# Perceiver of two layers on eight cores: rows laid by ScalarE, outputs in slices, softmax in halves, and gate tiles placed between the scan's blocks of scores

## The chip, the cores and the metric

One Trainium2 chip, all eight cores, one launch. The metric is the device time in microseconds of the slowest core, as the median of several runs. Each core has TensorE (matrix products, from SBUF into the eight banks of PSUM), VectorE, ScalarE, GpSimd and SyncE (here the DMA issuer); the engines run side by side and wait for each other on semaphores that the kernel sets by hand.

## The reference

Two batch elements, each of 128 rows of width 512 (`x`), attend to 2048 context rows of width 384. Six sublayers follow one another, each added to the residual `x`, each on a layer norm of it:

```python
x = x + xattn0(norm(x), ctx)    # 8 heads of 64 over 2048 keys, softmax, output product, bias
x = x + gla(norm(x))            # gated linear attention: 16 heads, keys 16, values 32
x = x + chosen(norm(x))         # sigmoid gate picks 64 of the 128 rows, 16-head attention among them
x = x + xattn1(norm(x), ctx)    # one head of 512 over 2048 keys, softmax
x = x + attn1(norm(x))          # 16 heads, score = dot^2 / (|q|^2 + |k|^2 - 2 dot + eps), causal, softmax
x = x + experts(norm(x))        # 16 experts of 128, sigmoid gates
```

In `gla` the scan is computed in a closed form: with `acum` the running sum of the logarithms of the gates, queries and keys are scaled by exponentials of differences of `acum`, in four blocks of 32 time steps; the masked scores (`gprob_t`) weigh the values; the result is normalised per head over its 32 values and multiplied by `gate * sigmoid(gate)`.

## The kernel before, in words

Cores 0 to 3 take the first batch element, 4 to 7 the second. Every core does the first four sublayers for all 128 rows; from the fifth on it computes queries, experts and output only for its own 32 rows. Everything is float32; products marked hi and lo are split in two fp32r parts and cost three fp32r products. A plain fp32 product shows as two records of TensorE in the profile.

There is no planner: each engine has its program written out by hand in its block (`@block.sync`, `gpsimd`, `scalar`, `vector`, `tensor`), runs it in order, and waits with `wait_ge` on counting semaphores. `link` makes an engine wait for its own last instruction, where the next reads what it wrote. PSUM is one tensor `PS` of eight banks of 512 columns; tables at the top name the bank of each result (`ROW_BANKS`, `SCAN_BANKS`, `GATE_BANKS`, ...). `stay_warm(n, bank)` is n products of the identity with itself whose result nobody reads.

- **Rows.** The residual of a sublayer is built in PSUM: `rows_into(i)` multiplies the identity by `X` (two fp32 products of 256 columns, one for each half of the row, each into its bank) and opens the accumulation; `add_product` adds the sublayer's output product on top and signals `rows_ps`. VectorE takes the moments (`moments`), ScalarE the inverse root (`inverse_root`), VectorE writes `XN` (`normed`), TensorE turns it. Rows 1 are those behind the first attention, rows 2 behind the scan, 3 behind the chosen attention, 4 behind the second cross attention, 5 behind the own attention.
- **First output product.** Heads go in pairs. Behind the last head's scores TensorE weighs chunks 0 and 1 of the last pair, then `output_product(range(3))` with `rows_into(1)` ahead of it, then turns `rinv`, weighs chunks 2 and 3 and adds the last slice.
- **Scan.** VectorE makes `dq` and the four `k_dec` from `acum`, ScalarE takes their exponentials; VectorE multiplies `q_dec`, spreads it over eight heads (`q_masked`, one instruction of 2048 columns), multiplies the four `k_dec`, centres the values `gv`, and masks each block of scores into `gprob_t`. TensorE: value product, gate tiles 0 and 1 (each four products of 128 columns), the four blocks of scores (each two products of 256 columns), `rows_into` half 1, the sixteen weighings, gate tile 2, `variance(0)`, gate tile 3, `variance(1)`, `rows_into` half 0, the output product in two pairs of slices. ScalarE: exponential of gate tiles 0 and 1, sigmoid, two squares, exponential of tile 2, `inverse_deviation(0)`, exponential of tile 3, sigmoid, `inverse_deviation(1)`.
- **Chosen attention.** The selection matrix `f_sel` is written twice by VectorE (L1068), multiplies `XN`; the softmax goes in two halves of four head pairs; TensorE turns the probabilities, weighs, turns `f_o` and multiplies by `fw_o`.
- **Context output.** Chunks of 512 keys are weighed one by one into banks 4 to 7 and added with their weights into `c_o` (`add_chunk`); `c_o` is turned in three slices, copied at once (`c_ot`) and multiplied by `cw_v`.
- **Own attention.** Into bank 2 TensorE sums the denominator: `dist_eps`, the squares of the queries, -2 times the dot, the squares of the keys; bank 7 holds the dot alone. ScalarE squares the dot and inverts the denominator by `Ln` and `Exp`, two halves; softmax on VectorE and ScalarE; the four tiles of probabilities are turned and copied (`a_pt`) in one piece, then weighed with `a_v`.

## Time and profile before

| what | value |
|---|---|
| runs | 260.49, 260.62, 260.76 us; median 260.62 |
| profiled execution | 260.49 us, span 258.8 us (slowest core 0; the others 257.5 to 258.5) |
| busy share of the span | TensorE 96%, its weight loads 78%, VectorE 51%, ScalarE 44%, GpSimd 12% |
| granted TensorE clock, mean | 1.000 on seven cores, 0.999 on one |
| HBM read | 35.24 MB, 136 GB/s over the span |

The span reaches from the first to the last instruction of a core; the device time holds some 1.7 us around it. "Busy" of TensorE counts the warm products too, and says nothing of whether something waits for it; the chain of waits, followed back from the last instruction, does. In the timeline a row is a group of like instructions in a row: its start, the time from its first start to its last end, the engine, the line, the tiles. The line of nearly every product is that of the helper `mm` (L1243) or `turn` (L1268), so the tiles tell them apart.

### The profile page before, as it was taken

The numbers are of one execution on the slowest core, as the hardware profiler recorded it, in microseconds if no ns is written. First come the engines' busy times: TensorE is split into PE (matmuls) and PEld (weight loads), VectorE is DVE, ScalarE is ACT, GpSimd is POOL, SyncE is SP. The second block draws the span as 40 slices with busy tenths as digits, with TensorE's granted clock in tenths as the row PEclk, the third lists the DMA queues.
The fourth block names the chain that finished last, engine by engine and source line by source line (L and its number), as shares of the span: only waits on it lengthen the run. The fifth ranks groups of instructions, "written<-read, shape, count | busy, mean of one in ns | idle before, by whom it ended". The sixth has DMA issues, their size and how long they took to land.

```text
span 258.8 us, 4395 instructions; the slowest of 8 cores (257.5 to 258.8 us)
## 1 busy us (share of the span) xinstructions
PE 247.9 (96%) x1773; PEld 201.2 (78%) x1773; DVE 133.1 (51%) x270; ACT 114.1 (44%) x260; POOL 32.2 (12%) x41
## 2 busy tenths in 40 slices
PE   7999999999999999999999989799999999999996
PEld 7778889888887788888878858766698898695662
DVE  0469264646066686767506693636303461527422
ACT  1168456356352777666624428723422420125210
POOL 1000600000000000000732200095311000100000
PEclk9999999999999999999999999999999999999999
DMA  5994700000000400497799870350039599998000
GB/s 133 290 288 38 238 0 4 1 0 0 3 0 0 162 3 0 110 266 276 205 291 232 318 251 9 73 213 0 3 109 339 169 300 292 259 306 303 3 3 11
DMA packets 24035, 35.58 MB, mean 137 GB/s; under 512 B 4208, under 2 KB 10432, under 8 KB 24016
## 3 DMA queue, kind: packets, MB, share of 16 engines
q1 hardware_dynamic: 23584, 34.52, 43.5%
q10 hardware_dynamic: 432, 0.79, 1.0%
q8 instruction: 14, 0.23, 0.4%
q14 instruction: 5, 0.04, 0.1%
HBM read 35.24 MB, written 0.07 MB: 136 GB/s over the span
## 4 chain that ended last, share of the span: by engine, by line
PE 80%; DVE 10%; ACT 3%; DMA 3%; issue 3%; SPq 0%; DVEq 0%; ACTq 0%
PE PS L1243 66%; PE PS L1268 11%; DMA ctx_in<-in_ctx 3%; PE PS L1827 3%; DVE bn L852 1%; DVE gprob_t L1031 1%; DVE XN L860 1%; DVE negmax L904 0%; ACT rstd L583 0%; DVE f_o L1106 0%; DVE mv L854 0%; DVE k_dec L1018 0%; DVE k_dec L1007 0%; DVE xn_own L860 0%; ACT rstd L584 0%
## 5 line engine op out<-in xcount | busy, mean ns | idle before, releaser
L868 DVE TENSOR_TENSOR kst<-PS,kst 64x512 fp32r<-64x512 f32 x32 | 22.0, 688 | 23.4 <-ACT kst L573 22.8
L573 ACT ACTIVATE kst<-PS 64x512 fp32r<-64x512 f32 x32 | 18.9, 592 | 13.2 <-PE PS L1243 12.7
L620 ACT ACTIVATE probs<-PS,negmax 128x512 f32<-128x512 f32 x32 | 21.6, 686 | 4.7 <-DVE negmax L907 4.7
L1243 PE MATMUL PS<-ident 128*128 128x128 f32 x132 | 20.3, 302 | 1.6 <-POOL ident L506 1.6
L1243 PEld LDWEIGHTS PS<-ident 128*128 128x128 f32 x132 | 18.3, 213 | 3.4 <-issue 1.6
L904 DVE TENSOR_REDUCE negmax<-PS 128x1 f32<-128x1024 f32 x16 | 19.2, 1219 | 2.0 <-PE PS L1243 2.0
L1243 PE MATMUL PS<-wkv_hi,ct_hi 128*128 128x512 f32 x48 | 19.1, 397 | 0.0
L1243 PE MATMUL PS<-wkv_lo,ct_hi 128*128 128x512 f32 x48 | 18.7, 390 | 0.0
L1243 PE MATMUL PS<-wkv_hi,ct_lo 128*128 128x512 f32 x48 | 18.7, 390 | 0.0
L1243 PE MATMUL PS<-ct_hi,wkv_hi 128*128 128x512 f32 x48 | 18.0, 396 | 0.3 <-DVE wkv_lo L868 0.2
L1243 PE MATMUL PS<-ct_lo,wkv_hi 128*128 128x512 f32 x48 | 17.9, 394 | 0.0
L1268 PE MATMUL PS<-ident,probs 128*128 128x128 f32 x128 | 17.7, 272 | 0.0
L1243 PE MATMUL PS<-ct_hi,wkv_lo 128*128 128x512 f32 x48 | 17.7, 390 | 0.0
L1268 PEld LDWEIGHTS PS<-ident,probs 128*128 128x128 f32 x128 | 15.3, 140 | 3.1 <-ACT probs L620 0.2
L551 POOL TENSOR_TENSOR cx_lo<-cx,cx_hi 128x1536 fp32r<-128x1536 f32 x4 | 13.7, 3438 | 30.2 <-ACT cx_hi L573 30.2
L914 DVE COPY probs_t<-PS 128x512 f32<-128x512 f32 x16 | 10.9, 687 | 9.7 <-PE PS L1268 9.7
L1243 PE MATMUL PS<-probs_t,vx 128*64 128x128 f32 x256 | 15.7, 276 | 0.0
L573 ACT ACTIVATE vx<-PS 128x512 f32<-128x512 f32 x14 | 8.4, 601 | 15.7 <-PE PS L1243 15.7
L1243 PEld LDWEIGHTS PS<-probs_t,vx 128*64 128x64 f32 x256 | 13.8, 137 | 1.5 <-issue 1.5
L1243 PE MATMUL PS<-kst,q_hi 128*128 128x512 f32 x32 | 14.3, 447 | 0.4 <-ACT probs L620 0.4
L537 POOL CAST gwv_hi<-gwv 128x512 fp32r<-128x512 f32 x4 | 2.4, 609 | 91.6 <-DMA gwo<-in_L_attn_Wo 91.6
L573 ACT ACTIVATE probs_t<-PS 128x512 f32<-128x512 f32 x16 | 9.5, 601 | 8.2 <-PE PS L1268 8.2
(315 smaller groups left out, 488.1 us busy)
## 6 DMA issues: line engine op xcount, KB each, us to landing
e_val<-in_L_ffn_values SPq DMA_DIRECT2D x4, 1024.0 KB, 12.4
cx<-in_ctx SPq DMA_DIRECT2D x2, 1536.0 KB, 10.6
ctx_in<-in_ctx SPq DMA_DIRECT2D x3, 768.0 KB, 8.5
wq_x<-in_L_xattn_Wq SPq DMA_DIRECT2D x1, 1024.0 KB, 13.3
wo_x<-in_L_xattn_Wo SPq DMA_DIRECT2D x1, 1024.0 KB, 6.6
gwv<-in_L_attn_Wv SPq DMA_DIRECT2D x1, 1024.0 KB, 7.7
gwg<-in_L_attn_Wg SPq DMA_DIRECT2D x1, 1024.0 KB, 13.6
gwo<-in_L_attn_Wo SPq DMA_DIRECT2D x1, 1024.0 KB, 15.6
```

The source lines that it names most:

```text
L551: pool.tensor_tensor(cx_lo[:, here, :], cx[:, here, :], cx_hi[:, here, :].bitcast(F32), ALU.subtract).then_inc(cxlo_done, 1)
L573: return act.activation(out_ap, in_ap, ACT.Copy, scale=scale)
L620: act.activation(probs[:, j, :], PS[:, j, :], ACT.Exp, bias=negmax[:, n:n + 1], accum_out=sums[:, n, j:j + 1]).then_inc(exp_done, 1)
L852: ins = dve.bn_stats(bn[0:rows, c, :], PS[0:rows, ROW_BANKS[i][c], 0:W])
L860: dve.tensor_scalar(xn[:, half], PS[0:rows, ROW_BANKS[i][c], 0:W], mv[0:rows, 0:1], rstd[0:rows, :], ALU.subtract, ALU.mult).then_inc(xn_r ...
L868: return dve.tensor_tensor(out_ap, full, high.bitcast(F32), ALU.subtract)
L904: ins = dve.tensor_reduce(negmax2[:, n, i:i + 1], PS[:, 2 * i:2 * i + 2, :], AX.XY, ALU.max, negate=True)
L914: dve.tensor_copy(probs_t[n % 3][:, j, :], PS[:, TURN_BANKS[(NCH * n + j) % len(TURN_BANKS)], :]).then_inc(pt_dve, 1)
L1031: dve.tensor_tensor(gprob_t[0:n, :, t], PS[0:n, SCAN_BANKS[i], :].rearrange("p (h t) -> p h t", t=BLK), upto[0:n, t].unsqueeze(1).to_broad ...
L1243: return pe.matmul(bank_ap, lhsT, rhs, start=first, stop=last)
L1268: return pe.transpose(out_ap, in_ap, ident[0:n, 0:n])
L1827: ins = pe.matmul(PS[tile(g, OWN), bank, 0:width], lhsT(g, k), rhs(g, k), start=k == 0, stop=k == slices - 1)
```

## The change

Six places are edited.

- Rows 1, 2 and 4 are no longer brought into PSUM by TensorE. A short fp32r product of whatever lies in `ct_hi` (or `cx_hi`) opens the accumulation (`open_rows`), ScalarE then writes `X` over it (`lay_rows`), and the output product waits for `laid_done`. The openings stand: for rows 1 ahead of the last pair's weighing of chunk 0, for rows 2 behind the blocks of scores, for rows 4 ahead of the last chunk's weighing. Rows 3 and 5 stay.
- In the scan `q_masked` is written in four pieces (two halves of time, two groups of heads), the first two ahead of `k_dec` 0, the others ahead of `k_dec` 2. Gate tile 1 goes behind block 0 of the scores, tile 2 behind block 2; tile 3 takes tile 2's place behind the weighings.
- `f_sel` is written in one instruction.
- In the chosen attention `sum_inverse(0)` goes ahead of the copy `f_pt`, and one `stay_warm` ahead of the `fw_o` product goes.
- `c_o`'s last addition, its turns, copies and products go slice by slice.
- In the own attention the dot goes once through TensorE; VectorE copies it (`a_dot`) and adds it to the denominator. The turned probabilities are copied and weighed in halves, the first copy by ScalarE; `a_v` is added between the two halves of the normalisation.

```diff
+COT_BANKS = (5, 6, 0)
+        a_dot = at("a_dot", PREG + 36864, [P, KD, P])
...
@@ -578,6 +581,10 @@
+def lay_rows(i, c, count):
+    act.wait_ge(opened_ps, count)
+    copy(PS[:, ROW_BANKS[i][c], 0:W], X[:, HALVES[c]]).then_inc(laid_done, 1)
+
@@ -655,6 +662,8 @@
     take_turned(n, 2)
+lay_rows(1, 0, 1)
+lay_rows(1, 1, 2)
 take_rinv(HEAD_PAIRS - 1)
@@ -708,9 +717,12 @@
 gate_sigmoid(0)
+act.wait_ge(x_done, 2)
+lay_rows(2, 1, 3)
+gate_exp(2, GU2_PS)
 square_weighed(0)
 square_weighed(1)
-gate_exp(2, GU2_PS)
+lay_rows(2, 0, 4)
 inverse_deviation(0)
@@ -783,8 +795,12 @@
 take_chunk_hi(3)
-act.wait_ge(cot_ps, 1)
-copy(c_ot[:, :, :], by_tile(5, KC)).then_inc(cot_done, 1)
+act.wait_ge(bias_added, 2)
+lay_rows(4, 0, 5)
+lay_rows(4, 1, 6)
+for d in range(KC):
+    act.wait_ge(cot_ps, d + 1)
+    copy(c_ot[:, d, :], PS[:, COT_BANKS[d], 0:P]).then_inc(cot_done, 1)
@@ -793,16 +809,18 @@
 act.activation(a_k2[:, :, :], a_kt[:, :, :], ACT.Square).then_inc(a_act, 1)
-act.wait_ge(a_ps, ADOT_PS)
-act.activation(a_d2[:, :, :], by_tile(7, KD), ACT.Square, scale=-0.5).then_inc(a_act, 1)
-act.wait_ge(a_ps, ADEN_PS)
-for pair in PAIRS_OF_TILES:
-    link(act.activation(a_inv[:, pair, :], by_tile(2, KD)[:, pair, :], ACT.Ln))
+act.wait_ge(a_dve, ADOT_DONE)
+act.activation(a_d2[:, :, :], a_dot[:, :, :], ACT.Square, scale=-0.5).then_inc(a_act, 1)
+for i, pair in enumerate(PAIRS_OF_TILES):
+    act.wait_ge(aden_done, i + 1)
+    link(act.activation(a_inv[:, pair, :], a_inv[:, pair, :], ACT.Ln))
     act.activation(a_inv[:, pair, :], a_inv[:, pair, :], ACT.Exp, scale=-1.0).then_inc(ainv_done, 1)
...
                    accum_out=a_sum[:, m:m + 1]).then_inc(aexp_done, 1)
+act.wait_ge(a_ps, APT0_PS)
+copy(a_pt[:, 0:2, :], by_tile(0, 2)).then_inc(a_act, 1)
 act.wait_ge(esel_in, 16)
@@ -1009,10 +1027,14 @@
 link(dve.tensor_tensor(q_dec[:, :], PS[:, 4, 0:GF * P], dq[:, :], ALU.mult))
-dve.tensor_tensor(q_masked[:, :, :], q_dec[:, :].unsqueeze(1).to_broadcast([P, HPF, GF * P]),
-                  head16[:, :].unsqueeze(2).to_broadcast([P, HPF, GF * P]), ALU.mult).then_inc(qmask_done, 1)
 dve.wait_ge(g_act, KSC_DONE)
 for i in range(NBLK):
+    if i % 2 == 0:
+        for f in range(GF):
+            cols = slice(f * P + BLK * i, f * P + BLK * (i + 2))
+            dve.tensor_tensor(q_masked[:, :, cols], q_dec[:, cols].unsqueeze(1).to_broadcast([P, HPF, 2 * BLK]),
+                              head16[:, :].unsqueeze(2).to_broadcast([P, HPF, 2 * BLK]), ALU.mult
+                              ).then_inc(qmask_done, 1)
     n = BLK * (i + 1)
@@ -1064,11 +1086,9 @@
                               ALU.is_equal, ALU.mult, accum_out=rank_eq[:, 0:1]))
-for i in range(2):
-    dve.tensor_scalar(f_sel[:, i, :], iota_key[:, 0:CAP], rank_gt[:, 0:1], rank_eq[:, 0:1], ALU.subtract,
-                      ALU.is_equal).then_inc(sel_done, 1)
-
-dve.wait_ge(sel_done, 2)
+dve.tensor_scalar(f_sel[:, :, :], iota_key[:, 0:CAP].unsqueeze(1).to_broadcast([P, 2, CAP]), rank_gt[:, 0:1],
+                  rank_eq[:, 0:1], ALU.subtract, ALU.is_equal).then_inc(sel_done, 1)
+dve.wait_ge(sel_done, 1)
 dve.tensor_scalar(f_gate[:, :, :], f_sel[:, :, :], gsel[:, 0:1], None, ALU.mult).then_inc(f_dve, 1)
@@ -1110,10 +1130,11 @@
 shifted(1, 3)
+dve.wait_ge(fexp_done, 1)
+sum_inverse(0)
 dve.wait_ge(ft_ps, 1)
...
 dve.wait_ge(fexp_done, 2)
-sum_inverse(0)
 sum_inverse(1)
@@ -1167,7 +1188,10 @@
 link(add_chunk(2))
-add_chunk(3).then_inc(co_done, 1)
+dve.wait_ge(co_ps, NCH)
+for d in range(KC):
+    dve.scalar_tensor_tensor(c_o[:, tile_cols(d)], PS[:, 4 + NCH - 1, tile_cols(d)], c_weight[:, NCH - 1:NCH],
+                             c_o[:, tile_cols(d)], ALU.mult, ALU.add).then_inc(co_done, 1)
@@ -1190,6 +1214,13 @@
+dve.wait_ge(a_ps, ADOT_PS)
+dve.tensor_copy(a_dot[:, :, :], by_tile(7, KD)).then_inc(a_dve, 1)
+dve.wait_ge(a_dve, ADOT_DONE)
+dve.wait_ge(a_ps, ADEN_PS)
+for pair in PAIRS_OF_TILES:
+    dve.tensor_tensor(a_inv[:, pair, :], by_tile(2, KD)[:, pair, :], a_dot[:, pair, :], ALU.add
+                      ).then_inc(aden_done, 1)
 for i, pair in enumerate(PAIRS_OF_TILES):
@@ -1201,10 +1232,11 @@
                       ALU.mult).then_inc(ap_done, 1)
-dve.wait_ge(a_ps, AV_PS)
-dve.tensor_tensor(a_v[:, :], PS[:, 5, :], a_bv[:, :], ALU.add).then_inc(a_dve, 1)
-dve.wait_ge(a_ps, APT_PS)
-dve.tensor_copy(a_pt[:, :, :], by_tile(0, KD)).then_inc(a_dve, 1)
+    if i == 0:
+        dve.wait_ge(a_ps, AV_PS)
+        dve.tensor_tensor(a_v[:, :], PS[:, 5, :], a_bv[:, :], ALU.add).then_inc(a_dve, 1)
+dve.wait_ge(a_ps, APT1_PS)
+dve.tensor_copy(a_pt[:, 2:4, :], by_tile(2, 2)).then_inc(a_dve, 1)
 dve.wait_ge(a_ps, AO_PS)
@@ -1417,12 +1449,14 @@
+def open_rows(i, c, spare=ct_hi):
+
+    mm(PS[:, ROW_BANKS[i][c], 0:W], spare[:, 0, 0:P], spare[:, 0, 0:W], True, False).then_inc(opened_ps, 1)
+
...
         pe.wait_ge(wo_in, 16)
-        pe.wait_ge(bias_added, 1)
-        pe.wait_ge(exp_done, NCH * (XH - 1) + 3)
-        rows_into(1)
+        pe.wait_ge(laid_done, 2)
     pe.wait_ge(ot_done, slices[-1] + 1)
@@ -1440,6 +1474,9 @@
     pair = n // 2
+    if n == XH - 1:
+        open_rows(1, 0)
+        open_rows(1, 1)
     if n % 2:
@@ -1499,12 +1536,11 @@
 gate_tile(0)
-gate_tile(1).then_inc(g_ps, 1)
 pe.wait_ge(x_done, 2)
-pe.wait_ge(qmask_done, 1)
 pe.wait_ge(g_act, KSC_DONE)
...
     n = BLK * (i + 1)
+    pe.wait_ge(qmask_done, GF * (i // 2 + 1))
     pe.wait_ge(kdec_done, i + 1)
@@ -1513,10 +1549,14 @@
     ins.then_inc(gs_ps, 1)
+    if i == 0:
+        gate_tile(1).then_inc(g_ps, 1)
+    if i == 2:
+        gate_tile(2).then_inc(g_ps, 1)
 pe.wait_ge(gpt_done, NBLK - 2)
-pe.wait_ge(x_done, 2)
-rows_into(2, (1,))
+open_rows(2, 1)
 pe.wait_ge(gpt_done, NBLK)
+open_rows(2, 0)
@@ -1531,13 +1571,12 @@
-gate_tile(2).then_inc(g_ps, 1)
+gate_tile(3).then_inc(g_ps, 1)
 pe.wait_ge(own_ready, 4)
 variance(0)
-gate_tile(3).then_inc(g_ps, 1)
 variance(1)
-rows_into(2, (0,))
+pe.wait_ge(laid_done, 4)
 pe.wait_ge(gy_done, 1)
@@ -1547,7 +1586,7 @@
 stay_warm(4, 7)
-pe.wait_ge(sel_done, 2)
+pe.wait_ge(sel_done, 1)
 for half, bank in ((0, 5), (1, 2)):
@@ -1634,7 +1673,6 @@
 turn_chosen_output(1, 2)
-stay_warm(1, 5)
 pe.wait_ge(fwo_in, 16)
@@ -1721,17 +1759,26 @@
 weigh_chunk(2)
+pe.wait_ge(cpt_dve, NCH)
+open_rows(4, 0, cx_hi)
+open_rows(4, 1, cx_hi)
 weigh_chunk(3)
-pe.wait_ge(bias_added, 2)
-rows_into(4)
-pe.wait_ge(co_done, 1)
-for d in range(KC):
-    ins = turn(PS[:, 5, tile(d)], c_o[:, tile(d)])
-ins.then_inc(cot_ps, 1)
-stay_warm(1, 4)
+def turn_context_output(d):
+    pe.wait_ge(co_done, d + 1)
+    turn(PS[:, COT_BANKS[d], 0:P], c_o[:, tile(d)]).then_inc(cot_ps, 1)
+
+def add_context_output(d):
+    pe.wait_ge(cot_done, d + 1)
+    add_product(4, lambda d: c_ot[:, d, :], cw_v, (d,), KC - 1)
+
+turn_context_output(0)
+turn_context_output(1)
 pe.wait_ge(cwv_in, 16)
-pe.wait_ge(cot_done, 1)
-add_product(4, lambda d: c_ot[:, d, :], cw_v, range(KC), KC - 1)
+pe.wait_ge(laid_done, 6)
+add_context_output(0)
+turn_context_output(2)
+add_context_output(1)
+add_context_output(2)
@@ -1773,8 +1820,6 @@
 ins.then_inc(a_ps, 1)
-for m in range(KD):
-    mm(PS[:, 2, tile(m)], query(a_qm, m), a_kt[:, m, :], False, False)
 pe.wait_ge(a_act, AK2_DONE)
@@ -1784,19 +1829,30 @@
 pe.wait_ge(esel_in, 16)
-stay_warm(2, 1)
-for m in range(KD):
-    pe.wait_ge(ap_done, m // 2 + 1)
-    ins = turn(PS[:, 0, tile(m)], a_p[:, m, :])
-ins.then_inc(a_ps, 1)
 for k in range(KD):
...
 ins.then_inc(e_ps, 1)
-stay_warm(2, 3)
-pe.wait_ge(a_dve, APT_DONE)
-for m in range(KD):
-    ins = mm(PS[:, 1, tile(m)], a_v[:, tile(m)], a_pt[:, m, :], True, True)
-ins.then_inc(a_ps, 1)
+
+def turn_own_probs(half, bank):
+    pe.wait_ge(ap_done, half + 1)
+    for m in range(2):
+        ins = turn(PS[:, bank, tile(m)], a_p[:, 2 * half + m, :])
+    ins.then_inc(a_ps, 1)
+
+def weigh_own(half):
+    for m in (2 * half, 2 * half + 1):
+        ins = mm(PS[:, 1, tile(m)], a_v[:, tile(m)], a_pt[:, m, :], True, True)
+    return ins
+
+turn_own_probs(0, 0)
+stay_warm(2, 1)
+pe.wait_ge(a_dve, AV_DONE)
+pe.wait_ge(a_act, APT0_DONE)
+weigh_own(0)
+turn_own_probs(1, 2)
+stay_warm(1, 3)
+pe.wait_ge(a_dve, APT1_DONE)
+weigh_own(1).then_inc(a_ps, 1)
 pe.wait_ge(awo_in, 16)
```

## Rows read from the trace of the kernel before

**Rows 1.** The chain that ended last, shares of the span (page).
```profile
PE 80%; DVE 10%; ACT 3%; DMA 3%; issue 3%; SPq 0%; DVEq 0%; ACTq 0%
```

**Rows 2.** Timeline, first output product: start us, us, engine, line, tiles, count.
```profile
128.79 1.13 PE L1243 MATMUL PS<-X,ident 128*128 128x256 f32 x4
...
132.66 0.28 ACT L573 ACTIVATE rinv_b<-PS 128x128 f32<-128x128 f32 x1 [5.33 <-PE PS L1268]
```

**Rows 3.** Timeline of the scan.
```profile
147.56 2.29 DVE L1012 TENSOR_TENSOR q_masked<-q_dec,head 128x2048 f32<-128x2048 f32 x1
...
147.83 1.95 PE L1243 MATMUL PS<-XT,gwg 128*128 128x128 f32 x16
...
149.77 1.02 DVE L1018 TENSOR_TENSOR k_dec<-k_dec,k_sc 128x64 f32<-128x64 f32 x4
...
150.13 3.93 PE L1243 MATMUL PS<-q_masked,k_dec 128*32 128x256 f32 x16 [0.36 <-DVE k_dec L1018]
...
152.25 2.55 DVE L1031 TENSOR_TENSOR gprob_t<-PS,upto 32x512 f32<-32x512 f32 x4
...
154.85 1.08 PE L1243 MATMUL PS<-gprob_t,gv 128*32 128x128 f32 x32 [0.35 <-DVE gprob_t L1031]
...
157.49 0.47 ACT L705 ACTIVATE grs<-PS,ln_eps 128x256 f32<-128x256 f32 x1
```

**Rows 4.** Timeline at the token selection.
```profile
166.79 0.54 DVE L1068 TENSOR_SCALAR f_sel<-iota_key,rank_gt,rank_eq 128x64 f32<-128x64 f32 x2
...
167.36 0.29 DVE L1072 TENSOR_SCALAR f_gate<-f_sel,gsel 128x128 f32<-128x128 f32 x1
```

**Rows 5.** Timeline of the chosen attention's end.
```profile
177.65 0.42 DVE L1114 COPY f_pt<-PS 128x256 f32<-128x256 f32 x1 [0.50 <-PE PS L1268]
...
177.99 0.41 DVE L1096 TENSOR_REDUCE f_sum<-f_p 128x4 f32<-128x256 f32 x1
...
179.31 1.21 DVE L1106 TENSOR_TENSOR f_o<-PS,f_rinv 64x128 f32<-64x128 f32 x4
...
180.84 0.49 PE L1243 MATMUL PS<-ident 128*128 128x128 f32 x2
...
181.26 1.95 PE L1243 MATMUL PS<-fw_o,f_ot 128*64 128x256 f32 x16
```

**Rows 6.** Timeline of the context output.
```profile
214.94 1.02 PE L1243 MATMUL PS<-X,ident 128*128 128x256 f32 x4
...
215.21 0.62 DVE L1149 SCALAR_TENSOR_TENSOR c_o<-PS,c_weight,c_o 128x384 f32<-128x384 f32 x1 [1.53 <-PE PS L1243]
...
216.47 0.49 ACT L573 ACTIVATE c_ot<-PS 128x384 f32<-128x384 f32 x1 [4.90 <-PE PS L1268]
...
217.10 2.83 PE L1243 MATMUL PS<-cw_v,c_ot 128*128 128x256 f32 x12 [0.45 <-ACT c_ot L573]
```

**Rows 7.** Timeline of the own attention.
```profile
230.22 1.95 PE L1243 MATMUL PS<-a_kt,a_qm 128*128 128x128 f32 x16
...
232.01 1.02 PE L1243 MATMUL PS<-a_k,head_sum 128*128 128x512 f32 x2
...
233.07 0.38 ACT L800 ACTIVATE a_inv<-PS 128x256 f32<-128x256 f32 x1 [1.16 <-PE PS L1243]
...
239.41 1.11 PE L1243 MATMUL PS<-a_pt,a_v 128*128 128x128 f32 x8
...
240.56 0.56 ACT L573 ACTIVATE a_ot<-PS 32x128 f32<-32x128 f32 x2 [1.31 <-PE PS L1243]
```

**Rows 8.** The chain, fp32r products of 384 columns: start us, us, what.
```profile
205.27 2.33 PE PS L1243 x12
```

**Rows 9.** Timeline, VectorE instructions of 128 columns that read PSUM.
```profile
154.71 0.60 DVE L1038 SCALAR_TENSOR_TENSOR guo<-PS,g_bg,gsig 128x128 f32<-128x128 f32 x2
```

**Rows 10.** Timeline, TensorE's longest wait behind the start.
```profile
165.67 0.32 PE L1268 MATMUL PS<-ident,gsel 128*128 128x128 f32 x1 [0.86 <-ACT gsel L732]
```

**Rows 11.** Granted TensorE clock in 40 slices, in tenths, on the page.
```profile
PEclk9999999999999999999999999999999999999999
```

More of the change, by code:

```diff
@@ L346, in perceiver_program @@
         rows_ps, v_late = sem("rows_ps"), sem("v_late")
+        opened_ps, laid_done = sem("opened_ps"), sem("laid_done")
         g_ps = sem("g_ps")
@@ L356, in perceiver_program @@
             sem(n) for n in ("kdec_done", "qmask_done", "gzero", "gs_ps", "gpt_done", "go_ps"))
-        gsig_done, gsq_done, guo_done, gvar_ps, grs_done, gy_done = (
-            sem(n) for n in ("gsig_done", "gsq_done", "guo_done", "gvar_ps", "grs_done", "gy_done"))
-        z_done, ez_done, gsel_done, grow_ps, sel_done = (
-            sem(n) for n in ("z_done", "ez_done", "gsel_done", "grow_ps", "sel_done"))
+        gsig_done, gsq_done, gvar_ps, grs_done, gy_done = (
+            sem(n) for n in ("gsig_done", "gsq_done", "gvar_ps", "grs_done", "gy_done"))
+        z_done, gsel_done, grow_ps, sel_done = (sem(n) for n in ("z_done", "gsel_done", "grow_ps", "sel_done"))
         f_ps = sem("f_ps")
@@ L385, in perceiver_program @@
         a_ps = sem("a_ps")
-        AXT_PS, AQP_PS, AQ_PS, AK_PS, ADOT_PS, ADEN_PS, AV_PS, APT_PS, AO_PS, AOP0_PS, AOP1_PS = range(1, 12)
+        AXT_PS, AQP_PS, AQ_PS, AK_PS, ADOT_PS, ADEN_PS, AV_PS, APT0_PS, APT1_PS, AO_PS, AOP0_PS, AOP1_PS = range(1, 13)
         a_act = sem("a_act")
-        AQM2_DONE, AK2_DONE, AD2_DONE = range(1, 4)
+        AQM2_DONE, AK2_DONE, AD2_DONE, APT0_DONE = range(1, 5)
+        aden_done = sem("aden_done")
         aexp_done, aot_act, aot_dve = sem("aexp_done"), sem("aot_act"), sem("aot_dve")
         a_dve = sem("a_dve")
-        AXT_DONE, AQP_DONE, AQM_DONE, AK_DONE, AV_DONE, APT_DONE, AOP_DONE = range(1, 8)
+        AXT_DONE, AQP_DONE, AQM_DONE, AK_DONE, ADOT_DONE, AV_DONE, APT1_DONE, AOP_DONE = range(1, 9)
         ainv_done, amax_done, ap_done = (sem(n) for n in ("ainv_done", "amax_done", "ap_done"))
```

## The prediction

> **What bounds the kernel now.** I read the chain of waits first: TensorE holds 80% of it, VectorE 10%, ScalarE 3%, and one DMA wait at the start 3% [rows 1]. So a microsecond is won where TensorE does less while nothing else is late, or where one of the short serial hand-overs (normalisation, gates, softmax) loses an instruction. Then I read the timeline of the stretches that the diff touches, since each has its own limit: in the first output product TensorE is the limit [rows 2]; in the scan it is VectorE, whose row is gapless from 147.56 to 154.80 while TensorE stands 0.36 us before the scores and 0.35 us before the weighing [rows 3]; in the token selection, the chosen attention and the two last attentions the three engines hand over to each other [rows 4 to 7].
>
> A TensorE group ends about 0.16 us after its successor may start: 230.22 + 1.95 = 232.17 against a next start at 232.01 [rows 7]. So 16 records of 128 columns occupy 1.79 us, one gate tile (8 records) 0.89, and the four products of 128 columns in the attention 0.89.
>
> **First output product: -0.62.** `rows_into(1)` (four records, 1.13 - 0.16 = 0.97) goes. The same four take 1.02 at 214.94 [rows 6]; the 0.11 more is the start after the narrow `probs_t,vx` tiles, which the product's first record now pays. Gain 0.86. Two opening products of 256 fp32r columns come in ahead of the last weighing: 12 of 384 columns take 2.33 [rows 8], 0.19 each with the end counted, so 0.11 to 0.13 for 256; 0.24 for both. ScalarE lays the rows: two copies of 256 columns, about 0.38 each by the nearest row (a 256-column read of PSUM [rows 7]; bounds 0.28 to 0.63, since no row shows a write to PSUM by ScalarE). It idles 5.33 us before 132.66, so from 127.33 [rows 2], and would be done at 128.1, at the upper bound 128.6; TensorE asks at 128.79 + 0.24 = 129.03. Hidden. All behind it moves up by 0.62 (bounds 0.45 and 0.75).
>
> **Scan: +1.09.** The step that speaks against the change. All times are those of before.
> VectorE: `q_masked` was one instruction, 2.21 from its start to the next. Now it is four of 512 columns; four such take (154.71 - 152.25) = 2.46 [rows 3]. So 0.25 more in all, and two of the four stand ahead of the first `k_dec`: that one ends at 147.56 + 1.23 + 0.22 = 149.00, and block 0 of the scores can start 0.14 later (as 150.13 behind 149.77 + 0.22), at 149.15 instead of 150.13.
> TensorE: gate tile 0 ends at 148.72. Then block 0 (0.95), gate tile 1 (0.89), blocks 1 and 2 (1.9), gate tile 2 (0.89), block 3 (0.86), and about 0.1 at each of the three changes of tile width that the order adds. The blocks by the 16 records from 150.13 that last 3.93 - 0.16. Sum: 149.15 + 5.49 + 0.3 = 154.9 for the end of block 3, where it was 153.9.
> The last `gprob_t` now waits for that block, 0.15 to 0.2 behind it: start 155.07 (was 154.10), end 155.76 (was 154.80). Before, VectorE had been the late one and all four blocks were waiting for it; the gate tile put ahead of block 3 is what turns this round. The opening product for bank 1 stands behind the same wait, 0.12 more. The weighing starts at 155.94 instead of 154.85: +1.09.
> Nothing gives it back. Behind the weighing there was one gate tile ahead of `variance(0)`, and there is one now (3 for 2). The gate tile that used to stand between the two variances is gone, but there TensorE waited for `grs` of ScalarE. ScalarE's order from 157.49 on stays: two `grs`, the exponential of tile 3, two sigmoid steps, two `grs`. Its two new copies fall in its idle stretches. Bounds: +0.5 if the score blocks run closer, +1.4 if each change of width costs 0.2.
>
> **Token selection: -0.16.** Two `f_sel` of 64 columns (0.54 in all) become one of 128. The nearest row is `f_gate`, 128 columns, 0.29; a 64-column `f_sel` is itself 0.31, since it reads two per-row numbers, so I take 0.38. Bounds 0.29 and 0.54, -0.25 to 0 [rows 4].
>
> **Chosen attention: -0.60.** `sum_inverse(0)` (0.41 and 0.18, with hand-overs 0.66) moves in front of the `f_pt` copy, where VectorE stood 0.50 waiting [rows 5]. The copy is late by 0.07, the weighing with it. `f_o` no longer waits for two inversions but for the first weighed half: 179.03 for 179.31, -0.28. Then the two warm records of 180.84 go. They fell into the stretch in which ScalarE copied the second half of `f_ot`, but the first two slices of the product need only the first half: the product starts 0.3 behind the last turn, as other changes of tile width do here, at 180.66 instead of 181.26, and reaches slice 2 at 181.36, when the second `f_ot` (180.94) is there. Bounds -0.28 (the product still waits) and -0.65.
>
> **Context output: -0.31.** `rows_into(4)` was hidden: TensorE had it done when `c_o` came at 215.83 [rows 6]. The two openings in front of the last weighing are not: +0.24. The final addition goes in three pieces of 128 columns; such a piece has the start-to-start time 0.26 and length 0.34 of `guo` [rows 9]. The first piece ends at 215.21 + 0.24 + 0.34 = 215.79 (all of it before: 215.83). From `c_o` to the copy it was 0.64 with three turns, now 0.42 with one (a turn is one record of 0.11); the copy is of 128 columns (about 0.28) instead of 384 (0.49). So the product begins at 216.63 for 217.10, -0.47. The remaining turn stands within it, 0.16. Product end -0.31; the second half's moments see that. Bounds -0.1 and -0.45.
>
> **Own attention: -0.63.** The four products of the dot into bank 2 (0.89) go. VectorE now adds the dot from a copy: denominator ready at 232.18 instead of 233.07, addition 0.42, `Ln` at 232.66, -0.41, and an input in SBUF costs 0.03 more: -0.38 for the exponentials and the normalised scores. Then the tail: `a_v` moves between the two halves of the normalisation (VectorE 0.61, inside the wait for the exponentials but for 0.1), the first half of `a_pt` is copied by ScalarE and weighed while the second is normalised. Second half normalised at 237.82, turned at 238.26, copied (0.42) at 238.70 to 239.12, weighed from 239.22 with two products (0.45) instead of four from 239.41 (0.89): `a_ot` at 239.92 for 240.56, -0.64 [rows 7]. Bounds -0.3 and -0.8.
>
> **Sum.** -0.62 + 1.09 - 0.16 - 0.60 - 0.31 - 0.63 = -1.23. The profiled execution took 260.49 (span 258.8 and 1.7 around it), so 259.26; it was the fastest of the three runs, whose median is 0.13 higher: 259.4. I state 259.3. No transfer is last on the path behind the first 10 us, and no load moves by more than the work in front of it.
>
> **Rivals.**
> 1. *The scan costs nothing* (its gate tiles give back behind the weighing what they take ahead). For it: two gate tiles fewer behind the blocks. Against it: the chain there goes through ScalarE. 260.5 - 2.32 = 258.2. Chance 0.13.
> 2. *Half of the small gains are lost*, to hand-overs that the four shortened chains find in their place (`f_ot`, the pieces of `c_ot`, `a_v` between the halves): 1.16 of gain against 1.09 of scan, 260.4, no difference. For it: three of the gains rest on orders that no row shows. Chance 0.10.
> 3. *Slower: TensorE's clock falls.* The new wait ahead of the weighing is 155.94 - 154.9, about 1.0, with one short opening in it, longer than the 0.86 of the longest wait behind the start, behind which the clock is still granted in full [rows 10]; the change also takes warm records away. From the weighing to the second product TensorE is busy for some 7 us; at 1.2 instead of 2.4 GHz half of them on the path would add 3.5: 260.5 - 1.2 + 3.5 = 262.8. It decides the sign from 1.2 us of loss on. Against it: no slice of the profile has a reduced clock [rows 11]. The Trainium skill, "TensorE: Matmul & The Clock Gate", Part 1, holds that the reduced clock is the default state and that activity releases it, so idle stretches invite its return; by that rule this rival would be more than a remainder, and the trace so far does not show it in any wait of this kernel. Chance 0.05.
> The forecast keeps 0.70; its own range is 258.8 to 259.8. The rest, 0.02, is slower by causes not named. A difference of 0.2% (0.5 us) is about what a measurement here can tell: faster is the forecast, rival 1 and a little of 2, 0.84; same 0.09; slower 0.07. Range 258.1 to 260.1, which takes in rival 1 and the near side of 2.
>
> **What would show it.** Scan: in the profile after, the row of the last `gprob_t` has a wait on TensorE in front of it, and the weighing starts some 8.4 us behind `q_masked` (was 7.3). If VectorE's row is still gapless there, the scan step is wrong. First product: no TensorE wait in front of the `wo_x` product. Chosen attention: `fw_o` product within 0.5 us of the last `f_o`. Context: 1.2 us from the last addition's first piece to the product's start, or less. Own attention: `Ln` 0.4 us nearer to the dot and `a_ot` 0.63 nearer to `a_qm`. A granted clock under 1.0 behind the scan makes rival 3. The prediction is wrong as a whole if the time lies above 260.1 or below 258.1.

## The result: 259.67 us, and the profile after

The changed kernel takes 259.67 us (median of six runs, 259.48 to 260.20) beside 260.66 (260.49 to 260.76) for the kernel before in the same session: ratio 0.9965, 95% interval 0.9952 to 0.9978, or -0.99 us. The interval leaves out 1, so it is faster, and the time lies inside the predicted range of 258.1 to 260.1.

The two profiled executions are compared by stages. Each number below is the distance between the starts of two rows, as a median over cores 4 to 7. The whole spans (258.8 before, 258.1 after) would mislead here: the profiled execution after was the slowest of its six (260.20), and the last exponential of the first attention, which the change does not touch, starts anywhere from 124.2 to 125.4 us on the eight cores before and from 124.6 to 125.8 after. In most executions of the experiments further down, which ran in other sessions, cores 0 to 3 had a granted clock of 0.98 to 0.99 in the mean (the kernel before too; why is open) and lost the time in one stage alone, the chunk scores to the `cw_v` product (23.03 for 21.85 on core 0 of the first experiment, at a granted clock of 0.81 from 198 to 210 us while TensorE had no gap), which is why the readings go by cores 4 to 7.

| stage, from which row to which | before | after | difference | predicted |
|---|---|---|---|---|
| first output product: last row of the exponentials of `probs` to the moments (`mv`) behind the product | 10.57 | 9.88 | -0.69 | -0.62 |
| scan: `q_masked` to the last `gprob_t` | 6.54 | 7.53 | +0.99 | +0.97 |
| scan: last `gprob_t` to the weighing | 0.75 | 1.06 | +0.31 | +0.12 |
| scan: weighing to the next moments | 8.91 | 8.83 | -0.08 | 0 |
| moments to the `f_sel,XN` product | 3.62 | 3.44 | -0.18 | -0.16 |
| `f_sel,XN` to `f_o` | 11.94 | 11.68 | -0.26 | -0.28 |
| `f_o` to the `fw_o` product | 1.95 | 1.69 | -0.26 | -0.32 |
| chunk scores to the `cw_v` product | 22.33 | 21.86 | -0.47 | -0.47 |
| `cw_v` product to the moments | 3.33 | 3.44 | +0.11 | +0.16 |
| these moments to the next (own attention) | 23.60 | 23.05 | -0.55 | -0.63 |

The rows sum to -1.08; the stages not listed are equal to 0.01. The first stage is the steadiest of all: 10.57 to 10.58 on each of the eight cores before, 9.87 to 9.88 on each of them after.

From the page after: the granted clock of TensorE in 40 slices, and the chain that ended last.

```profile
PEclk9999999999999999999999999999999999999999
...
PE 82%; DVE 10%; ACT 4%; issue 2%; POOL 0%; DVEq 0%; ACTq 0%; POOLq 0%
```

The chain is still TensorE's, 82% for 80% [rows 1], and no slice has a reduced clock. The timeline after, core 0 (start us, us, engine, line, tiles, count, and the idle time before with what ended it), first output product:

```profile
125.88 0.48 PE L1275 MATMUL PS<-ct_hi 128*128 128x256 f32 x2
...
126.40 0.73 ACT L576 ACTIVATE PS<-X 128x256 f32<-128x256 f32 x2
...
128.19 2.86 PE L1275 MATMUL PS<-wo_x,ot_x 128*128 128x256 f32 x12
```

The two openings are the `ct_hi` row, and ScalarE writes `X` into PSUM in 0.73 for the two halves. The product has no wait in front of it, and the row of four `X,ident` records [rows 2] is gone. The scan:

```profile
146.10 1.29 DVE L1035 TENSOR_TENSOR q_masked<-q_dec,head 128x512 f32<-128x512 f32 x2
...
147.67 1.02 PE L1275 MATMUL PS<-q_masked,k_dec 128*32 128x256 f32 x4 [0.29 <-DVE k_dec L1040]
...
148.63 1.16 PE L1275 MATMUL PS<-XT,gwg 128*128 128x128 f32 x8
...
149.71 2.11 PE L1275 MATMUL PS<-q_masked,k_dec 128*64 128x256 f32 x8
...
150.99 1.86 DVE L1053 TENSOR_TENSOR gprob_t<-PS,upto 32x512 f32<-32x512 f32 x3
151.66 1.05 PE L1275 MATMUL PS<-XT,gwg 128*128 128x128 f32 x8
152.55 1.03 PE L1275 MATMUL PS<-q_masked,k_dec 128*128 128x256 f32 x4
153.23 0.47 PE L1275 MATMUL PS<-ct_hi 128*128 128x256 f32 x1
153.62 0.69 DVE L1053 TENSOR_TENSOR gprob_t<-PS,upto 128x512 f32<-128x512 f32 x1 [0.77 <-PE PS L1275]
...
154.37 0.38 PE L1275 MATMUL PS<-ct_hi 128*128 128x256 f32 x1 [0.67 <-DVE gprob_t L1053]
154.68 1.08 PE L1275 MATMUL PS<-gprob_t,gv 128*32 128x128 f32 x32
```

Before, VectorE's row had no gap and the four `gprob_t` stood in one group [rows 3]. Now the fourth stands alone and waits 0.77 for TensorE, which has two gate tiles among the blocks of scores, the second directly ahead of the last block. Behind it TensorE waits 0.67 itself, and the opening at 154.37 stands between that wait and the weighing. It has to: it writes bank 1, which holds the last block of scores until VectorE has masked it (`SCAN_BANKS` and `ROW_BANKS` in the kernel).

The end of the chosen attention, and the denominator of the own attention:

```profile
178.63 1.21 DVE L1126 TENSOR_TENSOR f_o<-PS,f_rinv 64x128 f32<-64x128 f32 x4 [0.38 <-PE PS L1275]
178.90 0.70 PE L1275 MATMUL PS<-X,ident 128*128 128x256 f32 x2
179.53 0.70 PE L1300 MATMUL PS<-ident,f_o 64*128 64x64 f32 x4
...
180.32 1.95 PE L1275 MATMUL PS<-fw_o,f_ot 128*64 128x256 f32 x16
...
229.83 1.02 PE L1275 MATMUL PS<-a_k,head_sum 128*128 128x512 f32 x2
230.03 0.69 DVE L1218 COPY a_dot<-PS 128x512 f32<-128x512 f32 x1 [1.33 <-PE PS L1275]
...
230.96 0.76 DVE L1222 TENSOR_TENSOR a_inv<-PS,a_dot 128x256 f32<-128x256 f32 x2 [0.24 <-PE PS L1275]
231.42 0.42 ACT L816 ACTIVATE a_inv<-a_inv 128x256 f32<-128x256 f32 x1
```

`f_o` waits for the weighed half and no longer for the inversions, and the two warm records of [rows 5] are gone; but an `X,ident` row lies now between `f_o` and its turns. `Ln` starts 1.59 behind the start of the `head_sum` product, where it was 1.06 [rows 7]; it is 0.37 earlier all the same, since that product starts 0.89 behind the first product of the dot, where it was 1.79.

### The profile page after: what moved, and what is told of

Its sections match the earlier page's. It is cut to its first block, busy times and chain, and to the rows that moved or that the text cites. A ratio compares the mean times of both kernels' runs of the same rounds, so it can differ in the third digit from the quotient of the medians.

```text
span 258.1 us, 4378 instructions; the slowest of 8 cores (256.9 to 258.1 us)
## 1 busy us (share of the span) xinstructions
PE 245.8 (95%) x1753; PEld 198.7 (77%) x1753; DVE 134.7 (52%) x277; ACT 116.8 (45%) x269; POOL 32.8 (13%) x41
## 4 chain that ended last, share of the span: by engine, by line
PE 82%; DVE 10%; ACT 4%; issue 2%; POOL 0%; DVEq 0%; ACTq 0%; POOLq 0%
PE PS L1275 68%; PE PS L1300 11%; PE PS L1883 3%; DVE bn L870 1%; DVE negmax L922 1%; DVE XN L878 1%; DVE negmax L925 1%; DVE q_masked L1035 1%; ACT rstd L590 0%; DVE mv L872 0%; DVE k_dec L1025 0%; ACT probs L627 0%; DVE xn_own L878 0%; ACT rstd L591 0%; ACT c_p L782 0%
## 5 line engine op out<-in xcount | busy, mean ns | idle before, releaser
L1275 PE MATMUL PS<-ident 128*128 128x128 f32 x126 | 19.4, 306 | 1.6 <-POOL ident L509 1.6
```

What stands on the lines that cost most here:

```text
L1275: return pe.matmul(bank_ap, lhsT, rhs, start=first, stop=last)
```

## The experiments

Eleven runs follow, in three sessions on three chips, each session with the kernel before beside it; its median was 262.76, 262.36 and 261.54 us there, for 260.66 in the comparison above. The readings rest on the stages of cores 4 to 7 (mean granted clock 0.999 or more in every profile), whose medians repeat to 0.02 us. Seven runs were also timed against the kernel before, and their ratio is given; the four without a ratio have a single, profiled execution. "Moments to the end" is the distance from the moments behind the first output product to the last write of `x_own`: 119.87 before, 119.50 after.

**The scan undone, all else kept.** `q_masked` in one instruction, two gate tiles ahead of the scores and two behind them; the rows of the second product are still laid.

```
 gate_tile(0)
+gate_tile(1).then_inc(g_ps, 1)
 ...
-                if i == 0: gate_tile(1) ...
-                if i == 2: gate_tile(2) ...
```

> The changed kernel with the scan's order as before: q_masked in one instruction, gate tiles 0 and 1 ahead of the four blocks of scores, tile 2 behind the weighings, tile 3 behind variance(0). The laid rows of the scan stay. Theory A (the gate tile ahead of block 3 makes the last gprob_t wait for TensorE; 0.97 of the 1.2 us that the scan lost) : about 2.0 us faster than before (the five other parts gave 2.25 in the profile; 0.3 is left for the opening product of bank 1 ahead of the weighing). Rival B (the scan's loss comes from the laid rows: waits of ScalarE and TensorE for each other): stays at about 1.0 us faster, like the changed kernel. Rival C (the small gains do not add up without the scan's change): 1.2 to 1.5 us faster.

Moments to the end 118.61, which is 0.89 less than in the changed kernel; with the 0.69 of the first product it is 1.95 below the kernel before, as theory A has it; ratio to before 0.9932 (0.9890 to 0.9975). `q_masked` to the last `gprob_t` is 6.54 again, as before, but the weighing is still 1.06 behind it. So the placing of the tiles costs 0.99, and 0.31 comes from elsewhere:

```profile
150.51 2.54 DVE L1049 TENSOR_TENSOR gprob_t<-PS,upto 32x512 f32<-32x512 f32 x4
151.98 0.47 PE L1271 MATMUL PS<-ct_hi 128*128 128x256 f32 x1
153.11 0.39 PE L1271 MATMUL PS<-ct_hi 128*128 128x256 f32 x1 [0.67 <-DVE gprob_t L1049]
153.43 1.08 PE L1271 MATMUL PS<-gprob_t,gv 128*32 128x128 f32 x32
```

In this timeline (core 5) the second opening starts when the last `gprob_t` is there, and the weighing 0.32 behind it.

**The scan alone, on the kernel before.** The pieces of `q_masked` and the tiles between the blocks, with the rows added by TensorE as before.

> The kernel before with the scan's order of the changed kernel alone: q_masked in four pieces, gate tiles 1 and 2 between the blocks of scores, tile 3 behind the weighings; rows brought in by TensorE as before. Theory A: 0.9 to 1.0 us slower than before, the last gprob_t waits about 0.8 us for TensorE, and the weighing starts 8.25 us behind the first q_masked (7.29 before, 8.58 in the changed kernel, where an opening product stands ahead of it too). Rival B: no difference. Rival C: 1.2 slower.

Moments to the end 120.80, +0.93; ratio 1.0025 (0.9981 to 1.0068), an interval that takes in 1, so that the stages alone show it. They are 7.52, 0.75 and 8.83, and the weighing starts 8.27 behind `q_masked`, for 8.25 expected. The placing costs the same in either surrounding, and without the opening behind the last wait the weighing follows 0.75 behind the last `gprob_t`.

**The pieces alone, and tile 1 alone between the blocks.** Both on the changed kernel: the first has the four pieces of `q_masked` with the tiles as before, the second in addition gate tile 1 between blocks 0 and 1, with tile 2 left behind the weighing.

> The changed kernel with q_masked in four pieces as it is, but the gate tiles where they were before. Theory A: VectorE is gapless again and carries only the 0.25 us that three more instructions cost: 1.7 to 1.75 us faster than before, 0.25 slower than with the whole scan order undone. Rival D (the four pieces are what costs, since they put VectorE later by more than their length): about 1.0 us faster than before, like the changed kernel.

> The changed kernel with gate tile 1 left between blocks 0 and 1, and tile 2 back behind the weighings. Theory A: a threshold. Without tile 2 block 3 ends about 1.0 us earlier, before VectorE asks for it, so this is as fast as with both tiles moved out: 1.7 us faster than before. Rival E (each tile between the blocks costs the same, about 0.5 us): 1.35 us faster than before.

Moments to the end are 118.76 and 118.77, with the first product 1.80 and 1.79 below the kernel before (ratios 0.9922, 0.9884 to 0.9960, and 0.9932, 0.9891 to 0.9974), so that rivals D and E are out. `q_masked` to the last `gprob_t`: 6.54 with neither, 6.68 with the pieces, 6.69 with tile 1 between as well, 7.53 with tile 2 too. Of the 0.99, the three more instructions cost 0.14, tile 1 0.01, and tile 2 0.84, nearly its whole 0.89. From the timeline of the kernel with tile 1 between, core 5:

```profile
150.26 2.98 PE L1275 MATMUL PS<-q_masked,k_dec 128*64 128x256 f32 x12
151.52 2.46 DVE L1053 TENSOR_TENSOR gprob_t<-PS,upto 32x512 f32<-32x512 f32 x4
```

The four `gprob_t` stand in one group without a gap: VectorE is still the late one. It is a threshold: one tile fits into what TensorE won by starting the scores earlier, the second does not.

**Only the rows of the first and the fourth product laid.** The scan as before, and the rows of the second product by TensorE again.

```
-open_rows(2, 1)
+rows_into(2, (1,))
 pe.wait_ge(gpt_done, NBLK)
-open_rows(2, 0)
 ...
-pe.wait_ge(laid_done, 4)
+rows_into(2, (0,))
```

> The changed kernel with the whole scan as before, its rows brought in by TensorE as before (in time in which it waits for VectorE and ScalarE anyway); rows 1 and 4 laid. Read from the profile, from the start of q_masked to the moments of rows 2: theory A 16.19 us as in the kernel before (16.56 with the scan's rows laid, 17.41 in the changed kernel); rival F (the 0.31 us between the last gprob_t and the weighing are not the opening product but a loss that any order has) 16.5.

Scan stages 6.54, 0.75, 8.91, as in the kernel before; moments to the end 118.27, 1.23 less than in the changed kernel. Laying the second product's rows was a loss of 0.34 by itself (118.61 against 118.27): before, one half of its `X,ident` records lay in TensorE's wait for `gprob_t`, the other in its wait for `gyt`. Of the 0.34, 0.31 is the opening behind the wait, since the weighing follows at 0.75 again and rival F is out.

**The head mask by two engines, and the openings of rows 4 behind the last weighing.** On the kernel above. ScalarE writes half of `q_masked` (four heads, scale by `head16`), and `open_rows(4, ..)` stand behind `weigh_chunk(3)`.

```
+for h in range(4, HPF):
+    ins = act.activation(q_masked[:, h, :], q_dec[:, :], ACT.Identity, scale=head16[:, h:h + 1])
 ...
-open_rows(4, 0, cx_hi)
-open_rows(4, 1, cx_hi)
 weigh_chunk(3)
+open_rows(4, 0, cx_hi)
+open_rows(4, 1, cx_hi)
```

> As b1_rows1_and_4_only, with the openings of rows 4 behind the last chunk's weighing instead of ahead of it, and with heads 4 to 7 of q_masked written by ScalarE in four instructions of 256 columns while VectorE writes heads 0 to 3 in one. Theory A: VectorE was the limit of the scan and loses 1.06 us of work, TensorE's gate tiles then become the limit: the scan stretch (q_masked to moments of rows 2) 15.8 us for 16.19. Context (first chunk scores to the product with cw_v): 21.62 for 21.86, since TensorE waits for c_o anyway. Rival H (ScalarE's four instructions end after VectorE's and put the scores off): 16.2 or more.

`q_masked` to the next moments 15.76 for 16.19, and chunk scores to the `cw_v` product 21.62 for 21.86. Moments to the end 117.61. The 0.24 is what the prediction booked for the two openings; behind the weighing they are hidden by VectorE's last addition.

**Gate tile 1 behind the blocks of scores,** on the kernel above; ScalarE's sigmoid of tiles 0 and 1 moves behind its two squares.

> As b4_mask_on_two_engines, with gate tile 1 behind the four blocks of scores, in the wait for the last gprob_t, and ScalarE's sigmoid of tiles 0 and 1 behind its two squares. Theory A: the scores start 0.7 us earlier, the last gprob_t too, and the tile hides in the wait that remains: the scan stretch 15.1 us, all of it 3.3 us faster than the kernel before. Rival I (the tile ends behind the last gprob_t and ScalarE's late sigmoid puts the gates off): 15.8 or more, 2.6 faster.

This missed: `q_masked` to the next moments is 16.05, worse than the 15.76 that it started from (moments to the end 117.88; ratio to before 0.9884, 0.9866 to 0.9903). Its timeline, core 6:

```profile
145.71 1.71 ACT L699 ACTIVATE q_masked<-q_dec,head 128x256 f32<-128x256 f32 x4
...
147.67 3.93 PE L1275 MATMUL PS<-q_masked,k_dec 128*32 128x256 f32 x16 [0.65 <-DVE k_dec L1040]
...
151.44 1.05 PE L1275 MATMUL PS<-XT,gwg 128*128 128x128 f32 x8
151.64 0.69 DVE L1053 TENSOR_TENSOR gprob_t<-PS,upto 128x512 f32<-128x512 f32 x1 [0.18 <-PE PS L1275]
...
152.33 0.60 PE L1275 MATMUL PS<-X,ident 128*128 128x256 f32 x2
...
152.85 1.08 PE L1275 MATMUL PS<-gprob_t,gv 128*32 128x128 f32 x32
```

The scores started only 0.16 earlier against `q_masked`, since ScalarE's half ends at 147.42 (the wait is put down to `k_dec`, which was there by 147.1). And the tile with the rows fills 151.44 to 152.85, where `gprob_t` is handed over at about 152.4. The tile left one path and came back in another, as rival I has it; the gates were not put off, since the weighing to the next moments is 8.91 in both.

**The dot by TensorE again, the halves kept.** On the kernel with rows 1 and 4 laid.

```
+for m in range(KD):
+    mm(PS[:, 2, tile(m)], query(a_qm, m), a_kt[:, m, :], False, False)
```

> As b1_rows1_and_4_only, with the dot of the own attention again twice through TensorE and the denominator read from PSUM by ScalarE; the halves of the probabilities stay. From the moments of rows 4 to those of rows 5 it was 23.60 before and 23.05 in the changed kernel. Theory A (the two edits there give 0.37 and 0.2): 23.42. Rival G (only the later of the two edits counts, since the chain through a_v is as long as that through the denominator): 23.05.

This missed both theories: the own attention takes 23.94, more than 23.42 and 23.05 and even more than the 23.60 of before. Its timeline, core 6:

```profile
229.81 3.60 PE L1261 MATMUL PS<-aw_v,XT 128*128 128x512 f32 x8
...
233.33 1.05 PE L1261 MATMUL PS<-X,pick 128*32 128x256 f32 x4
...
233.56 0.43 DVE L1219 TENSOR_TENSOR a_p<-a_p,a_rinv 128x256 f32<-128x256 f32 x1
...
234.31 0.41 PE L1286 MATMUL PS<-ident,e_sel_raw 16*128 16x16 f32 x4
...
234.66 0.44 PE L1286 MATMUL PS<-ident,a_p 128*128 128x128 f32 x2
...
235.66 0.68 PE L1261 MATMUL PS<-a_pt,a_v 128*128 128x128 f32 x4
236.18 0.38 PE L1286 MATMUL PS<-ident,a_p 128*128 128x128 f32 x2
```

The first half of `a_p` is there at 233.99, but TensorE gets to its turns at 234.66: `aw_v`, `pick` and `e_sel_raw` stand in front of them (in the kernel before the turns stood ahead of `e_sel_raw`). The second half is normalised at 235.11 and turned at 236.18, behind the first half's weighing, 1.06 late; in the changed kernel this delay is 0.50. With the dot on TensorE this engine's own row is the late one, and the halves make it longer.

**Warm records away and the dot copied, each without its partner.** On the kernel before.

```
-stay_warm(1, 5)
 pe.wait_ge(fwo_in, 16)
 ...
-for m in range(KD):
-    mm(PS[:, 2, tile(m)], query(a_qm, m), a_kt[:, m, :], False, False)
```

> The kernel before with two edits of the change and none of its others: the pair of warm records in front of the chosen attention's output product is taken away (the move of the first inversion is not made), and in the own attention the dot is added by VectorE from a copy while the tail (one copy of a_pt, four weighing products behind it) stays as before. The two stand in different stages and are read apart. (1) From f_o to the product. Theory A: the warm records were all of this part of the gain; 1.69 us for 1.95, and the stretch from f_sel to f_o stays 11.94. Rival B: without the earlier inversion the copies of f_ot are no earlier, the product waits for them and nothing is won; 1.95. (2) Between the last two normalisations of the rows. Theory A, as in the prediction: the dot is worth 0.38 by itself, 23.22 for 23.60, since behind it VectorE and ScalarE set the pace; the halves gave the remaining 0.17. Rival B: TensorE's row sets the tail, so all 0.89 of its products come back, 22.7. Rival C: with no halves nothing comes back, 23.6.

`f_o` to the `fw_o` product: 1.53 for 1.95, less than the 1.69 of theory A. The warm records alone were worth 0.42, and the whole part 0.52, so moving the inversion brought 0.10 and not 0.28. The timeline of the changed kernel shows why: `f_o` came earlier, but the `X,ident` row (178.90) did not, and the turns now start 0.90 behind `f_o`, where in this kernel (core 5) it is 0.64:

```profile
178.19 0.70 PE L1252 MATMUL PS<-X,ident 128*128 128x256 f32 x2
178.22 1.21 DVE L1108 TENSOR_TENSOR f_o<-PS,f_rinv 64x128 f32<-64x128 f32 x4
...
178.86 0.33 PE L1277 MATMUL PS<-ident,f_o 64*128 64x64 f32 x2
...
179.74 1.95 PE L1252 MATMUL PS<-fw_o,f_ot 128*64 128x256 f32 x16
```

The own attention with the dot alone: 23.29, -0.31 of the 0.38 predicted. That is theory A; rivals B (22.7, and 1.95 for the first part) and C (23.6) are out. The halves bring 0.24 on top of it (23.05), and lose 0.34 without it.

**The changed kernel again, and the turns of the second half ahead of the first half's weighing.** The second is on the kernel with the mask by two engines.

```
 stay_warm(2, 1)
 pe.wait_ge(a_dve, AV_DONE)
-pe.wait_ge(a_act, APT0_DONE)
-weigh_own(0)
 turn_own_probs(1, 2)
-stay_warm(1, 3)
+pe.wait_ge(a_act, APT0_DONE)
+weigh_own(0)
```

> The changed kernel as it is, timed beside the next one on one chip. Theory A: 0.9 to 1.1 us below the kernel before, ratio 0.996; its stages as in its own profile (scan from q_dec to the second moments 17.4 us, last attention 23.05).

> The version with rows 1 and 4 laid, the scan's order as before, and the head mask shared by two engines, and now in the own attention the turns of the second half of the probabilities stand ahead of the first half's weighing, the second pair of warm records left out. Theory A: in the changed kernel these turns (237.56 in its trace) are late by their place in TensorE's order alone, since the normalised half is there at 237.05; the second copy and the last weighing move up by 0.40, the last stretch is 22.65 us for 23.05 and the kernel 117.2 us from the first moments to the end for 117.6 without this edit and 119.5 in the changed kernel. Rival B: the first weighing then waits for ScalarE's copy behind the turns and pushes nothing, but the last one has to stand in line: 0.1 or nothing, 22.95. Time: 2.0 to 2.6 us below the changed kernel on this chip by A, 1.9 by B.

The changed kernel: every stage behind the first output product as in its first profile (to 0.02), but the time does not confirm the gain here: 261.65 us median beside 261.54 for the kernel before, ratio 0.9983 (0.9946 to 1.0021), an interval that takes in both 1 and the 0.9965 of the comparison above. The new version: own attention 22.72 for 23.05, of the 0.40 expected 0.33; moments to the end 117.31; 259.58 us median beside 261.65 for the changed kernel and 261.54 for the one before; ratio to the latter 0.9889 (0.9831 to 0.9947). From its timeline, core 6:

```profile
234.40 0.41 PE L1300 MATMUL PS<-ident,a_p 128*128 128x128 f32 x2 [0.28 <-DVE a_p L1233]
...
234.65 1.39 PE L1275 MATMUL PS<-a_pt,a_v 128*128 128x128 f32 x8
234.85 0.42 DVE L1239 COPY a_pt<-PS 128x256 f32<-128x256 f32 x1 [0.59 <-PE PS L1300]
```

The same place in the changed kernel, core 6:

```profile
236.63 0.42 DVE L1233 TENSOR_TENSOR a_p<-a_p,a_rinv 128x256 f32<-128x256 f32 x1
...
237.56 0.38 PE L1300 MATMUL PS<-ident,a_p 128*128 128x128 f32 x2
237.78 0.39 PE L1275 MATMUL PS<-ident 128*128 128x128 f32 x2
237.98 0.42 DVE L1239 COPY a_pt<-PS 128x256 f32<-128x256 f32 x1 [0.92 <-PE PS L1300]
238.46 0.71 PE L1275 MATMUL PS<-a_pt,a_v 128*128 128x128 f32 x4 [0.29 <-DVE a_pt L1239]
```

There the second half is normalised at 237.05 and its turns start 0.50 later; now they start 0.15 behind it, waiting for VectorE alone, and the first weighing fills the time of the second copy. The warm pair that went too (237.78) had ended before the copy did at 238.40, so it held nothing up. By stages this version is 3.25 us below the kernel before (0.69 and 2.56), three times what the change brought.

## Why the prediction was right, and where its steps were off

- **First output product, -0.62; measured -0.69.** The mechanism holds: the stage is 9.88 in all ten profiles with the rows laid and 10.57 in all three without (the kernel before, the scan alone, the warm records alone). The copies are hidden: ScalarE had written the rows by 127.13, 1.06 ahead of the product. The term that was off is the two openings: in place of the 0.24 of the working, the weighing starts 0.17 later behind the last exponential (on core 5 at 125.88 behind 124.38 before, at 126.44 behind 124.78 after).
- **Scan, +1.09; measured +1.22.** The turn of the round was right: `gprob_t` waits for TensorE, and its last starts 7.52 behind `q_masked` on core 0, for 7.51 in the working. The steps on the way fit as well: the scores start 1.59 behind `q_masked`, as worked out. The 0.25 for the pieces was 0.14, but it is VectorE's and no term of the sum, which goes by TensorE from block 0 on; the part of the pieces that counts there is the earlier start. The second gate tile, booked at its 0.89, cost 0.84. The term that failed is the opening "for bank 1 ... 0.12 more": it costs 0.31 behind the wait. The 0.19 a record from [rows 8] is for records that follow their like; here an opening stands alone after a wait and ahead of narrow tiles, which may be why, and no run takes the two apart. The weighing is 8.58 behind `q_masked`, for 8.4 announced. "Nothing gives it back" held but for 0.08.
- **Token selection, -0.16; -0.18.** The single `f_sel` takes 0.34 for the 0.38 taken. That a `f_sel` is slower than `f_gate` because it reads two per-row numbers is not shown.
- **Chosen attention, -0.60; -0.52.** The parts were mis-assigned. The warm records were worth 0.42 (the working had 0.32), the earlier `f_o` 0.10 (it had 0.28). The working did not ask what stands in TensorE's order between the weighing and the turns, which is the `X,ident` row. Its sign held: the product starts 0.48 behind the end of the last `f_o`, for 0.5 announced.
- **Context output, -0.31; -0.36.** Start of the product -0.47 as worked out, 1.19 behind the first piece for 1.2 announced; the turn within it 0.11 for 0.16, the openings 0.24 as worked out and shown by moving them.
- **Own attention, -0.63; -0.55.** The dot 0.31 for 0.38, the halves 0.24 for 0.25. That the halves came out right is luck. From the end of the second normalisation to the second copy the working counts 0.88 (237.82 to 238.70). In the changed kernel it is 0.92 (237.05 to 237.98 on core 6), but 0.34 of it is a wait that the working does not have, the turns queued behind the first weighing; with the turns ahead it is 0.59 and the stage 0.33 shorter. So the working took 0.29 too much for the hand-over and nothing for TensorE's order, since it followed VectorE's chain only. The two edits do not add either: each alone changes the stage by -0.31 and +0.34, together by -0.55. `Ln` came 0.37 nearer to the dot for 0.4 announced, `a_ot` 0.55 nearer to `a_qm` for 0.63.
- **Rivals.** The scan was not free (rival 1), and of the small gains less than a tenth was lost (rival 2: the four chains gave 1.61 of 1.70). The clock did not fall (rival 3). The wait that the rival names is 0.67 and not 1.0, shorter than the 0.86 of [rows 10]. But a longer one came up that the prediction did not count: where gate tile 3 used to stand, TensorE now waits 1.10 for `grs` ahead of the second variance. Around both waits the clock is granted in full, by the changed kernel's rows, core 0 (the wait; then two stretches with the busy time by engine and the clock):

```profile
158.38 0.67 PE L1275 MATMUL PS<-gsq,head_sum 128*128 128x256 f32 x2 [1.10 <-ACT grs L715]
...
149.00:155.00 6.00, 5.33 (x42) 3.98 (x44) 4.99 (x11) 2.13 (x6) 0.00 (x0) 1.00 0.67 220
154.30:162.00 7.70, 6.40 (x58) 4.81 (x59) 2.84 (x9) 5.77 (x13) 0.00 (x0) 1.00 0.01 2
```

  Taking the warm records away ahead of `fw_o` had no price in the clock: it is 1.00 from 176 to 183 us in the kernel that does without them (core 5). The Trainium skill, "TensorE: Matmul & The Clock Gate", Part 1, says of the clock that "the default state is throttled, and activity releases the throttle"; in this kernel a wait of 1.10 between busy stretches did not bring that state back.

The sum gave 259.4, of which 259.3 was stated; measured are 259.67. The stages sum to -1.08 for -1.23 predicted, and the time moved by -0.99.

## What to carry to other kernels

Work placed into an engine's gaps is free only up to the point at which that engine becomes the late one: of two equal tiles moved among the scores the first cost 0.01 us and the second 0.84, so count the slack and move that much. When a hand-over gets earlier, look at what stands in the next engine's order between the old and the new time; an `X,ident` row ate 0.16 of 0.26, and turns queued behind a weighing cost 0.33. Replace work by a cheaper form only where it is on the path: the same laid rows gained 0.69 in the first product and lost 0.34 in the second, where the product they replaced had been hidden.

## What the runs showed of the hardware

- ScalarE's copy of 128x256 from SBUF into PSUM takes 0.38 to 0.39 us alone, two in a row 0.73 (0.69 in the context output): no dearer than such a copy out of PSUM (0.38).
- One opening of 256 columns costs 0.31 on the path behind a wait, where two in a row cost 0.24 among 384-column records and 0.17 behind the turns of `probs`.
- Splitting one VectorE instruction of 2048 columns into four of 512 added 0.14 to the path, 0.05 for each further instruction.
- A wait of 1.10 us of TensorE between busy stretches left its granted clock at 1.00 (154.3 to 162 us).
- Without warm records the `fw_o` product takes the same 1.95 as with them, at a granted clock of 1.00 in both.
